# A two-layer transformer on one core: the second layer's tail in one phase of two halves, heads joined inside the attention's last rounds, the experts' threshold by two bits a step

**Trace summary.** The page is one execution under the profiler, slowest core; times in us unless marked ns, Lnnn a source line. Parts: engine busy times, 40 slices in busy tenths (PEclk is TensorE's granted clock), DMA queues, the critical chain, the costliest instruction groups (busy, mean ns, idle before and its releaser), DMA issues. The chain is left out here.

```text
span 4592.8 us, 70181 instructions
## 1 busy us (share of the span) xinstructions
PE 3399.7 (74%) x26516; PEld 1757.7 (38%) x26516; DVE 3007.8 (65%) x4774; ACT 1849.7 (40%) x3500; POOL 84.1 (2%) x260
## 2 busy tenths in 40 slices
PE   5665986666976666976657963798779877978797
PEld 4553235552235552235543232323422342234223
DVE  5888856888847888737888733584367337723772
ACT  3331653331643332643332630175226423632462
POOL 0000000000000000000000000000000000000000
PEclk8786997776987786987886976798779887988797
DMA  1000001000100000100000101100010001000100
GB/s 44 0 0 30 22 10 33 0 0 30 31 6 28 0 3 28 31 6 28 0 17 14 31 1 37 48 22 1 5 49 22 1 5 49 22 0 6 59 11 5
DMA packets 70561, 83.96 MB, mean 18 GB/s; under 512 B 11344, under 2 KB 45648, under 8 KB 70352
## 3 DMA queue, kind: packets, MB, share of 16 engines
q1 hardware_dynamic: 63824, 73.36, 5.1%
q10 hardware_dynamic: 6528, 7.87, 0.5%
HBM read 45.35 MB, written 27.26 MB: 16 GB/s over the span
## 5 line engine op out<-in xcount | busy, mean ns | idle before, releaser
L287 PE MATMUL ps<-wt,ohp 128*128 128x100 bf16 x8448 | 607.7, 248 | 266.6 <-ACT wt L466 257.9
L797 DVE TENSOR_REDUCE shift_cols_again<-ps 128x1 bf16<-128x1024 f32 x512 | 607.6, 1223 | 199.5 <-PE ps L625 198.6
L797 DVE TENSOR_REDUCE shift_cols<-ps 128x1 bf16<-128x1024 f32 x512 | 607.3, 1223 | 159.5 <-PE ps L625 159.1
L790 ACT ACTIVATE probs<-ps 128x512 f32<-128x512 f32 x1024 | 544.9, 598 | 333.5 <-PE ps L645 331.6
L287 PEld LDWEIGHTS ps<-wt,ohp 128*128 128x128 bf16 x8448 | 556.9, 122 | 290.0 <-issue 243.6
L790 ACT ACTIVATE probs_again<-ps 128x512 f32<-128x512 f32 x1024 | 545.8, 598 | 302.8 <-PE ps L645 301.2
L625 PE MATMUL ps<-ka_again,qa_again 72*128 72x512 bf16 x1024 | 353.5, 432 | 92.6 <-DMA qa_again<-q_rows 77.0
L645 PE MATMUL ps<-qa_again,ka_again 73*128 73x512 bf16 x1024 | 358.2, 399 | 9.2 <-ACT probs_again L790 9.2
L645 PE MATMUL ps<-qa,ka 104*128 104x512 bf16 x1024 | 347.3, 387 | 20.4 <-DMA qa<-shift_rows 11.1
L485 ACT ACTIVATE pair_odd<-ps 128x400 f32<-128x400 f32 x352 | 176.9, 504 | 454.1 <-PE ps L287 452.6
L625 PE MATMUL ps<-ka,qa 103*128 103x512 bf16 x1024 | 341.6, 420 | 24.1 <-DVE shift_cols L797 21.6
(11 more groups left out here) (299 smaller groups left out, 3676.3 us busy)
## 6 DMA issues: line engine op xcount, KB each, us to landing
k_rows<-k_parts SPq DMA_DIRECT2D x12, 768.0 KB, 5.6
qa<-q_rows SPq DMA_DIRECT2D x128, 72.0 KB
ka<-k_rows SPq DMA_DIRECT2D x64, 144.0 KB
k_rows<-probs_again SPq DMA_DIRECT2D x36, 256.0 KB, 2.5
ka_again<-k_rows SPq DMA_DIRECT2D x64, 144.0 KB
qa_again<-q_rows ACTq DMA_DIRECT2D x64, 72.0 KB
qa_again<-q_rows SPq DMA_DIRECT2D x64, 72.0 KB
ka<-bias SPq DMA_DIRECT2D x64, 64.0 KB
```

What stands on the lines that cost most here:

```text
L287: last = nc.tensor.matmul(out[:, half, at:at + HQ], ohp[:, hf * LANES + 2 * a + u, st * P:(st + 1) * P], flat(wt[:, hf, part * LANES + 2 * ...
L790: nc.scalar.activation(probs[:, r % 2, i, :], scores_at(n), ACT.Exp, scale=SCALE).then_inc(s["exp_ready"], 1)
L797: nc.vector.tensor_reduce(m["shift_cols"][:, st % 2, 4 * i + t:4 * i + t + 1], at(("max", n)), AX.X, ALU.max, negate=True).then_inc(s["max ...
```

**Starting point.**

| what | value |
|---|---|
| median of 3 runs | 4598.41 us (4584.79 to 4601.27) |
| the profiled execution | 4594.55 us, span 4592.8 us |
| busy over the span | PE 74%, DVE 65%, ACT 40% |
| last rounds of an attention, 4466 to 4498 us | granted TensorE clock 1.00; PE busy 26.91 of 32 us, ACT 23.86, DVE 5.87 |
| what follows in the last sequence, 4498 to 4593 us | granted TensorE clock 0.69; PE busy 65.18 of 95 us, ACT 15.51, DVE 27.67 |

**Task.**

```python
# layer 0: clustered attention, then experts that choose their tokens
q, k, v = heads(x @ W_q), heads(x @ W_k), heads(x @ W_v)     # 16 heads of 8
out = improved_scores @ v                                    # softmax over 1024 keys
x = layernorm(x + out @ W_o)
probs = softmax(xt @ Wg)                                     # 4096 tokens, 8 experts
_, top_idx = top_k(probs.T, cap)                             # cap = 512 tokens for each expert
x = layernorm(x + sum_over_experts(gate * (gelu(xt @ W1[e]) @ W2[e])))
# layer 1: attention with a dense FFN, then a channel mix
x_in = x
x = x_in + softmax(rope(q) @ rope(k).T / sqrt(8)) @ v @ Wo + bo
y = x + relu(layer_norm(x, g2, beta2) @ W1 + b1) @ W2 + b2
x = layernorm(x_in + y)
xr, xk = mu_r * x + (1 - mu_r) * x_prev, mu_k * x + (1 - mu_k) * x_prev
x = layernorm(x + sigmoid(xr @ W_r.T) * (square(relu(xk @ W_k.T)) @ W_v.T))
```

**Modification.**

1. Heads are joined in attention itself. A unit is four heads over 512 tokens; after the last maxima, rounds 65 to 71 each turn one unit on TensorE and divide it on VectorE. Round 72 turns the joined first half back and round 73 projects it; the eighth unit and the second half follow the last round. This holds for both layers' attentions, four calls each.
2. The threshold is found by 15 digits of two bits: three trials are counted and their counts added in one product of three columns. The steps are written out, not a hardware loop.
3. The loads of the second layer's weights, with what is made from them, move into the phase that chooses the experts' tokens.
4. The second layer's six last phases become one phase, `tail`, in which each step works on 512 tokens at a time and the queues of TensorE, ScalarE and VectorE interleave the two halves. The output is stored in two parts.

```diff
# attention, TensorE
+            def turn_unit(u):
+                g, c = divmod(u, HALVES)
+                heads, base = unit_at(u)
+                pe.wait_ge(s["out_read"], u + 1)
+                if u >= 2:
+                    pe.wait_ge(s["unit_done"], u - 1)
+                for t in range(TILES // 2):
+                    last = nc.tensor.transpose(heads[:, t * P:(t + 1) * P], osb[:, g, c * COLS + t * P:c * COLS + (t + 1) * P], m["ident"][:])
+                if masked:
+                    for t in range(TILES // 2):
+                        for part in range(3):
+                            last = nc.tensor.matmul(base[:, t, 0:QUADS * W], oht[:, g, c * COLS + t * P:c * COLS + (t + 1) * P], t3[:, g, part], ...
+                last.then_inc(s["unit_turned"], 1)
             for r in range(ROUNDS + LEAD):
...
+                if ROUNDS < r <= ROUNDS + last_unit:
+                    if r == ROUNDS + 1:
+                        pe.wait_ge(s["shifts_copied"], STEPS)
+                    turn_unit(r - ROUNDS - 1)
+                if r == ROUNDS + last_unit + 1:
+                    turn_joined(0)
+                if r == ROUNDS + last_unit + 2:
+                    project_out(0)
             values(ROUNDS - 1)
+            turn_unit(last_unit)
+            turn_joined(1)
+            project_out(1)
# choose_experts, VectorE
-                with nc.vector.Fori(0, 30) as it:
-                    bstep(nc.vector.tensor_copy(bit_i[:], bit[:]))
-                    bstep(nc.vector.tensor_tensor(trial[:], found[:], bit_i[:], ALU.bitwise_or))
-                    bstep(nc.vector.tensor_scalar(junk[:], pT[:], trial[:].bitcast(F32), 0.0, ALU.is_ge, ALU.add, accum_out=count[:, 0:1]), s["counted"])
-                    dve.wait_ge(s["summed"], it + 1)
-                    bstep(nc.vector.tensor_scalar(kept[:], ps[:, 512:513], float(CAP), bit[:, 0:1], ALU.is_ge, ALU.mult))
-                    bstep(nc.vector.tensor_tensor(found[:], found[:], kept[:], ALU.bitwise_or))
-                    bstep(nc.vector.tensor_scalar(bit[:], bit[:], 0.5, None, ALU.mult))
+                for digit in range(DIGITS):
+                    place = float(4 ** (DIGITS - 1 - digit))
+                    step(nc.vector.tensor_scalar(trial[:], thirds[:], place, None, ALU.mult))
+                    step(nc.vector.tensor_tensor(trial[:], trial[:], found[:].broadcast_to([P, 3]), ALU.bitwise_or))
+                    for k in range(3):
+                        nc.vector.tensor_scalar(junk[:, k], pT[:], trial[:, k:k + 1].bitcast(F32), 0.0, ALU.is_ge, ALU.add,
+                                                accum_out=counts[:, k:k + 1]).then_inc(s["trial_counted"], 1)
+                    dve.wait_ge(s["trial_counted"], 3 * (digit + 1))
+                    dve.sem_inc(s["counted"], 1)
+                    dve.wait_ge(s["summed"], digit + 1)
+                    step(nc.vector.tensor_scalar(passed[:], ps[:, 512:515], float(CAP), 0.0, ALU.is_ge, ALU.add, accum_out=bit[:]))
+                    step(nc.vector.tensor_scalar(kept[:], bit[:], place, None, ALU.mult))
+                    step(nc.vector.tensor_tensor(found[:], found[:], kept[:], ALU.bitwise_or))
# tail, TensorE's queue (center, var, spread: the three products of layer norm k on half c)
+            center(0, 0)
+            center(0, 1)
+            var(0, 0)
+            var(0, 1)
+            spread(0, 0)
+            spread(0, 1)
+            up(0)
+            for u in range(2 * NF):
+                if u + 1 < 2 * NF:
+                    up(u + 1)
+                down(u)
+                if u == NF:
+                    center(1, 0)
+                if u == NF + 1:
+                    var(1, 0)
+                if u == NF + 2:
+                    spread(1, 0)
+            center(1, 1)
+            var(1, 1)
+            mix_in(0)
+            spread(1, 1)
+            mix_out(0)
+            mix_in(1)
+            center(2, 0)
+            mix_out(1)
+            var(2, 0)
+            center(2, 1)
+            spread(2, 0)
+            var(2, 1)
+            turn(0)
+            spread(2, 1)
+            turn(1)
# tail, VectorE's queue behind the first layer norm
+            add_dense(0)
+            keep(1, 0)
+            rstd(1, 0)
+            scale(1, 0)
+            mix_in(0)
+            add_dense(1)
+            keep(1, 1)
+            rstd(1, 1)
+            square_k(0)
+            scale(1, 1)
+            mix_in(1)
+            mix_out(0)
+            square_k(1)
+            keep(2, 0)
+            mix_out(1)
+            rstd(2, 0)
+            keep(2, 1)
+            scale(2, 0)
+            rstd(2, 1)
+            copy_out(0)
+            scale(2, 1)
+            copy_out(1)
```

More of the change, by code:

```diff
@@ L553, in attention @@
         t3 = m["t3"] if masked else None
+        y, yT = m["y"], m["yT"]
         def made_at(side, c, n):
@@ L715, in _, with turn_joined, project_out @@
                 pe.wait_ge(s["v_read"], 1)
+            def turn_unit(u):
[9 more added lines that the diff above has]
+                        for part in range(3):
+                            last = nc.tensor.matmul(base[:, t, 0:QUADS * W], oht[:, g, c * COLS + t * P:c * COLS + (t + 1) * P], t3[:, g, part],
+                                                    start=(part == 0), stop=(part == 2))
+                last.then_inc(s["unit_turned"], 1)
+            def turn_joined(c):
+                pe.wait_ge(s["unit_done"], last_unit + c)
+                for t in range(TILES // 2):
+                    last = nc.tensor.transpose(joined_at(c, 0)[:, t * P:(t + 1) * P], y[:, c * TILES // 2 + t, :], m["ident"][:])
+                last.then_inc(s["y_turned"], 1)
+            def project_out(c):
+                pe.wait_ge(s["yT_ready"], c + 1)
+                nc.tensor.matmul(joined_at(c, 1), wo[:], yT[:, c * COLS:(c + 1) * COLS], start=True, stop=True).then_inc(s["out_ready"], 1)
             for r in range(ROUNDS + LEAD):
@@ L913, in _ @@
                     nc.vector.tensor_copy(osb[:, g, c * COLS:(c + 1) * COLS], out_at).then_inc(s["out_read"], 1)
+                if ROUNDS < r <= ROUNDS + last_unit:
+                    join_unit(r - ROUNDS - 1)
+                if r == ROUNDS + last_unit + 1:
+                    copy_joined(0)
+                if r == ROUNDS + last_unit + 2:
+                    add_residual(0)
             dve.wait_ge(s["values_done"], ROUNDS)
             nc.vector.tensor_copy(osb[:, QUADS - 1, COLS:2 * COLS], out_at).then_inc(s["out_read"], 1)
[L918 to L976, removed]
@@ new lines, in choose_experts, with _ @@
+        for n in ("bq1", "bk1", "bq1s", "bk1s", "bo1", "fb2", "g1", "beta1", "g2", "beta2", "mu_r", "mu_k"):
+            plain[n] = dram[n].rearrange("(p o) -> p o", o=1)
+        with phase(nc, "experts", "loaded arranged_ready turned counted trial_counted summed ties_counted ties_summed chosen_ready turned_back dve_step") as (block, s):
+            @block.sync
+            def _(sp):
+                for n, src in plain.items():
+                    sp.dma_start(m[n][:], src).then_inc(s["loaded"], 16)
+                sp.wait_ge(s["loaded"], 16 * len(plain))
@@ L1089, in _ @@
                 last.then_inc(s["turned"], 1)
-                with nc.tensor.Fori(0, 30) as it:
-                    pe.wait_ge(s["counted"], it + 1)
-                    nc.tensor.matmul(ps[:, 512:513], m["same_expert"][:], count[:, 0:1], start=True, stop=True).then_inc(s["summed"], 1)
+                for digit in range(DIGITS):
+                    pe.wait_ge(s["counted"], digit + 1)
+                    nc.tensor.matmul(ps[:, 512:515], m["same_expert"][:], counts[:], start=True, stop=True).then_inc(s["summed"], 1)
                 pe.wait_ge(s["ties_counted"], 1)
@@ L1148, in _ @@
                 step(nc.vector.tensor_tensor(gate[:], sel[:], probs[:], ALU.mult))
+                nc.vector.memset(m["gate_rows"][:], 0.0)
+                nc.vector.tensor_copy(m["pick"][:], m["own_expert"][:].unsqueeze(2).broadcast_to([P, EXPERTS, P]))
+                dve.wait_ge(s["loaded"], 16 * len(plain))
+                for w in ("wq1", "wk1"):
+                    src = m[w][:].rearrange("p (f two) -> p f two", two=2)
+                    dst = m[w + "s"][:].rearrange("p (f two) -> p f two", two=2)
+                    nc.vector.tensor_copy(dst[:, :, 0:1], src[:, :, 1:2])
+                    nc.vector.tensor_copy(dst[:, :, 1:2], src[:, :, 0:1])
+                for n in ("r", "k"):
+                    nc.vector.tensor_scalar(m["rest_" + n][:], m["mu_" + n][:], -1.0, 1.0, ALU.mult, ALU.add)
 def experts(nc, m, ps, b):
@@ L1225, in _, with tail, half, bank @@
             nc.vector.tensor_tensor(xc[:], xc[:], ps[:, 3072:4096], ALU.add)
[L1228 to L1234, removed]
+def tail(nc, m, ps, out, b):
+    xa, xn, xc, hid, t1, t2 = m["xa"], m["xn"], m["xc"], m["hid"], m["t1"], m["t2"]
+    shifted = {"r": m["kT"], "k": flat(m["y"][:])}
```

(136 more changed lines are left out.)

173 lines of the change are left out of this document (83 added, 90 removed).

**After the run.** Run time went down by 4.3%.

The changed kernel takes 4399.69 us (4390.50 to 4406.11) against 4599.84 us (4584.79 to 4608.06): ratio 0.9567, 95% interval 0.9536 to 0.9598. The profiled execution's span is 4400.9 us against 4592.8 us, 191.9 us less.

The account below looks back on a forecast made before the run. Where the change acts, a chain of short steps and barriers, no full engine, was taken as the bound. Joining 70, threshold 26, loads 20 and tails 60 us sum to 176 us less: 4424 us predicted, range 4395 to 4462.

Parts of the forecast that it names:

- the same three terms: Whole kernel: joining saves 70 us, threshold with loads 46 us, tails 60 us; 176 us in sum.
- Joining the heads inside the last rounds: Both layers' attention: 17.5 and 13.2 us behind the rounds fall to 5.6 and 4.6 us; 70 us saved.
- The threshold by two bits: Choosing experts' tokens: 15 digits of about 3.65 us, 55 us, replace 30 steps of 2.7 us, 81 us; 26 us less.
- The loads under the threshold: Second layer's weight loads: VectorE's 19.32 us idle costs nothing under the threshold; 20 us saved with one barrier.
- The tail: End of second layer: 77 us becomes an estimated 62 us, 15 us saved each, times four, 60 us.
- the second half of the FFN covers half of the next norm: Tail: the FFN's second half runs over half of the next layer norm, part of the estimated 15 us.
- The five barriers that go: Tail: five barriers of over 1 us each go, part of the estimated 15 us.
- The clock: Tail: the granted clock of 0.69 will hardly rise, a reason for the estimate of 62 us.
- VectorE's order holds the second half back: Tail, behind the FFN: first half's mix queues ahead of second half's add, so halves overlap only in part; unsized.
- The way to a slower kernel: In-order queues: 56 joining rounds each grow 2.3 us, halves run serially, 20 us more per tail; 4680 us, slower chance 0.01.

**Why the prediction was right, and where a step of it was wrong.**

The cause of the 200 us (4599.84 to 4399.69): the work at three places was a chain of short steps between barriers, and the change takes steps, waits and barriers out of it. The sum over stages shows it: joining -71.3 us, the experts' threshold and the loads -56.1 us, the four tails (norm, FFN, norm, channel mix, norm and turning back at the end of the second layer) -67.2 us, all else together +2.7 us of a span that is 191.9 us shorter. The forecast of 4424 us came from the same three terms (70, 46 and 60 us; their sum, 176 us, off the 4598.41 us would give 4422). Undone alone, the joining costs 82 us and the tail 77 us in the kernel's time; the threshold and the loads were not undone alone.

*Joining the heads inside the last rounds: right.* It was forecast that the seven units would fit into idle time at 2 us per attention in layer 0 and 1 us in layer 1, and that 5.6 and 4.6 us would be left behind the rounds. Measured: 1.1 and 0.1 us, and 6.2 to 7.0 and 4.9 us. That the sum came so close is in part luck: layer 0 gave 9.2 us an attention for the 10 forecast, layer 1 8.6 us for 7.5. With the joining alone put back as a phase of its own the kernel took 4482.09 us.

*The threshold by two bits: the term was mis-sized.* A digit, which finds two bits, was put at 3.65 us: a step of 2.7 us, two counts of 0.5 us, and 0.05 us off for the loop's branch. So 26 us were forecast. A digit takes 3.0 us: counts that nothing waits between follow one another every 0.40 us, the 0.51 us for which VectorE stood idle between two steps of the hardware loop (2782.55 to 2783.06 us) are 0.03 us between two written-out digits (2698.52 to 2698.55 us), and the halving of the bit (0.15 us) goes too. Fifteen digits take 45 us against 81, so 36 us; these 10 us are the largest part of the forecast's error against the profiled execution.

*The loads under the threshold: right.* Twenty microseconds were forecast; from the last gate to the second layer's first copy it is 3.1 us (2754.01 - 2750.90) for 23.1 us before (2837.72 - 2814.67).

*The tail: about the size, by another mechanism, and so by luck.* It was forecast at 62 us and took 59.7. But the step that named its source failed: that the second half of the FFN covers half of the next norm. The overlap came about (the first half's three norm products start at 4356.67, 4359.35 and 4361.96 us, between the FFN's), but it bought nothing: with the interleaving across steps taken out (each step done for both halves before the next), the tails were shorter, 56.9 us on average for 59.7. What pays is that a step's halves hand over one by one: a kernel in one phase whose steps each waited for both halves of the step before had tails of 70.5 us on average, six phases 76.0. So one phase in place of six is worth 5.5 us a tail, handing over by halves 13.6, and the interleaving costs 2.8. The five barriers that go had been put at over 1 us each; in the last tail before, 0.92 to 1.36 us passed from a phase's last instruction to the next one's first, 5.5 us in sum.

*The clock: wrong.* It was forecast that the granted clock of 0.69 "will hardly rise". In the last sequence's tail it rose from 0.67 to 0.83, and the same 160 records of TensorE took 47.4 us for 56.7. Behind a short wait of TensorE (0.77 us) the second norm's three groups of products ran at a granted clock of 1.00, 2.14, 1.90 and 2.05 us with the steps in order; behind a wait of 3.51 us, in six phases, they ran at 0.50, 3.75, 3.41 and 3.76 us. That the wait has a part in the half speed was shown by filling it: with four products of no use in a wait of 4.70 us the centering behind it took 1.13 us at a granted clock of 1.00 for 2.07 us at 0.50, and the tails fell to 55.7 us on average. But the wait alone does not decide. With the steps handed over whole, the same wait of 3.25 us was followed by a granted clock of 1.00 in the first tail and of 0.56 to 0.57 in the three others. And most of the rise is not the work of handing over by halves: TensorE's busy time in a tail fell from 56.0 us on average to 54.3 with six phases kept and the other changes made, to 49.2 in one phase with steps handed over whole, and from there only to 47.9 with halves handed over. What sets the clock at each place stays open.

*VectorE's order holds the second half back: right.* The forecast gave this as the reason why the halves overlap only in part. With the second half's add moved ahead of the first half's mix, TensorE's wait fell from 4.70 to 1.63 us and the tails from 59.7 to 53.2 us on average. With that wait cut short the interleaving brings 3.7 us (53.2 us in the four tails of one execution, for the 56.9 us of steps in order); in the changed kernel the long wait cost more than that.

*Not foreseen: the norm and routing of layer 0 took 6.1 us longer.* No instruction there differs, and that the change is the cause is not shown. The windows over them, of the first and third sequence before and the first after:

```profile
677.10:692.02 14.92, 9.20 (x52) 7.65 (x52) 4.91 (x12) 4.43 (x7) 0.00 (x0) 0.81 0.00 1
2024.30:2042.95 18.65, 14.13 (x52) 11.69 (x52) 4.91 (x12) 4.54 (x7) 0.00 (x0) 0.50 0.00 0
```

```profile
667.93:686.77 18.84, 14.13 (x52) 11.70 (x52) 4.91 (x12) 4.54 (x7) 0.00 (x0) 0.50 0.00 0
```

The same 52 records take 14.1 us at a granted clock of 0.50 and 9.2 us at 0.81, and one execution of the kernel before has both. In the five other kernels that join inside the rounds, this stage, with the same code, took 67.0 to 72.8 us in its four calls; it took 67.1 us before, 73.1 in the changed kernel and 70.1 with the joining put back as a phase of its own.

*The way to a slower kernel did not come about.* Its conditions were joining rounds that each grow by a turn and a division (2.3 us) and halves that run one after another, 20 us more per tail. The rounds grew by 0.15 us in layer 0 (1.08 / 7) and 0.01 in layer 1, and the tails became 16.8 us shorter.

**What to carry to other kernels.**

Where short steps of several engines form a chain, cut each step in halves that hand over one by one before trying to interleave the steps: here that was worth 13.6 us of a tail of 76, one phase in place of six 5.5, and interleaving cost 2.8 until one VectorE step was moved, from where it brought 3.7. Price a wait of TensorE together with the speed that the trace shows behind it: here, behind a gap of 3.51 us, products that took 6.1 us at a granted clock of 1.00 took 10.9 at 0.50. Look for room in a loop's last rounds for work that must follow the loop, where another engine sets the round: here (ScalarE, 0.50 us of gap in 2.57) a round took 2.57 us with the joining's work on TensorE and VectorE, and 2.56 without.

**What the hardware showed that was not expected.**

More work made a stage shorter: with four products of no use, 3.6 us of TensorE's time, a tail took 55.7 us in place of 59.7. Short waits did not always go with full speed: in the last of these tails, behind 1.27 and 0.69 us, the channel mix's first product took 1.99 us at a granted clock of 0.52, and in its second half 1.12 us at 1.00. Nor did a long wait always go with half speed: behind the same wait of 3.25 us the second norm's products ran at a granted clock of 1.00 in one tail and of 0.57 in another.

The second layer up to its last maxima, with the same instructions, took 306 to 331 us a call over all these kernels, in step with the granted clock: 0.90 in the shortest call (306.17 us, steps handed over whole), 0.85 to 0.87 in those of 314 to 321 us, 0.82 in the longest. Windows over a short and the longest call, of the kernel with the add moved and of the one with the gap filled:

```profile
2757.03:3065.45 308.42, 267.66 (x1169) 91.98 (x1173) 202.38 (x201) 144.84 (x253) 0.00 (x0) 0.89 0.08 26
```

```profile
3173.56:3504.58 331.02, 291.12 (x1169) 99.18 (x1173) 203.13 (x201) 145.78 (x253) 0.00 (x0) 0.82 0.07 25
```

Four calls differ by up to 36 us in sum between kernels (1245.5 to 1282.0 us), more than several of the effects told here. So a change of 10 to 20 us in this kernel is read from its own stage in the trace, not from the kernel's time. What sets the clock in that stage was not tried.
